# The last two tiles of a macaron layer: the residual added by VectorE, the stores issued by SyncE

### What does this kernel compute?

```python
x = x + 0.5 * ffn(layernorm(x), W_r, W_k, W_v, mu_r, mu_k)
x = x + attention(layernorm(x), w_q, w_k, w_v, w_o)      # causal; scores / sqrt(1024)
x = x + 0.5 * ffn(layernorm(x), W_r, W_k, W_v, mu_r, mu_k)

def ffn(x, W_r, W_k, W_v, mu_r, mu_k):
    x_prev = x shifted down by one row, first row zero
    xr = mu_r * x + (1 - mu_r) * x_prev
    xk = mu_k * x + (1 - mu_k) * x_prev
    r = sigmoid(xr @ W_r.T)
    return r * (square(relu(xk @ W_k.T)) @ W_v.T)
```

### What was edited?

Of the last block, tiles 0 and 1 stay as they were. The residual of tiles 2 and 3 is added by VectorE, and SyncE issues their stores. The last tile's values are computed one bank after the other, and its gate, addition and store go by halves of 512 columns. The wait for all stores moves to SyncE.

```diff
@@ fill_plan
             for k, (what, m) in enumerate(RV):
-                put((what, n, m), (4, 6, 0, 2)[k % 4], 2)
+                if n == 2 * NB - 1 and k == 7:
+                    put(("v", n, m, 0), 2)
+                    put(("v", n, m, 1), 3)
+                else:
+                    put((what, n, m), (4, 6, 0, 2)[k % 4], 2)
@@ sp_ffn2, after its loop
+        last = 4 * BLK[2 * NB - 1]
+        e.wait_ge(last_add, 1)
+        e.dma_start(out=rows(out_hbm, last + 2), in_=x2[2][:]).then_inc(last_st, 16)
+        for h in range(2):
+            e.wait_ge(last_add, 2 + h)
+            e.dma_start(out=rows(out_hbm, last + 3)[:, 512 * h:512 * h + 512],
+                        in_=x2[3][:, 512 * h:512 * h + 512]).then_inc(last_st, 16)
+        for m in range(4):
+            e.wait_ge(out_st[m], 16 * (NB if m < 2 else NB - 1))
+        e.wait_ge(last_st, 48)
@@ pool_ffn2
-            for m in range(4):
+            for m in range(4 if n < 2 * NB - 1 else 2):
                 pool_add(e, n, m)
-        for m in range(4):
-            e.wait_ge(out_st[m], 16 * NB)
@@
+    def pe_v_last(e):
+
+        for h in range(2):
+            b, f = wait_bank(e, ("v", 2 * NB - 1, 3, h))
+            for c in range(8):
+                t = e.matmul(bank(b), c3(F2["relu"])[:, c, 384:512], c3(F2["wv"], 1024)[:, c, 512 * h:512 * h + 512],
+                             start=(c == 0), stop=(c == 7))
+            t.then_inc(f, 1)
@@ pe_ffn
+            elif n == 2 * NB - 1 and m == 3:
+                pe_v_last(e)
             else:
                 pe_v(e, n, m)
@@ dve_ffn2
-            for m in range(1, 4):
+            for m in range(1, 4 if n < 2 * NB - 1 else 3):
                 dve_gate(e, n, m)
+        n = 2 * NB - 1
+        wait_emptied(e, ("v", n, 2))
+        e.wait_ge(x2_ld[2], 16 * NB)
+        e.tensor_add(x2[2][:], x2[2][:], F2["r"][0][:]).then_inc(last_add, 1)
+        wait_emptied(e, ("r", n, 3))
+        e.wait_ge(x2_ld[3], 16 * NB)
+        for h in range(2):
+            v, f = wait_filled(e, ("v", n, 3, h))
+            r, x = F2["r"][1][:, 512 * h:512 * h + 512], x2[3][:, 512 * h:512 * h + 512]
+            e.scalar_tensor_tensor(r, v, 0.5, r, ALU.mult, ALU.mult).then_inc(last_gate, 1)
+            e.wait_ge(last_gate, h + 1)
+            e.tensor_add(x, x, r).then_inc(last_add, 1)
```

More of the change, by code:

```diff
@@ L273, in build_program @@
         sem(n) for n in ("d_done", "xk_done", "xr_done", "edge_done", "sq_done", "add_done"))
+    last_gate, last_add, last_st = sem("last_gate"), sem("last_add"), sem("last_st")
     cm_done, nm_done, f_done, resc_done, ls_done, li_done, av_done = (
```

### Where does the old version spend its time?

One profiled execution on the slowest core, in us unless ns is written; L12 is line 12 of the kernel. 1 busy time (PEld: TensorE's weight loads), 2 busy tenths in 40 slices (PEclk: granted clock), 3 DMA queues, 4 the chain that ended last, 5 costly groups with the idle time before them and its releaser, 6 DMA issues.

```text
span 1509.6 us, 20360 instructions; the slowest of 8 cores (1500.2 to 1509.6 us)
## 1 busy us (share of the span) xinstructions
PE 1420.3 (94%) x6624; PEld 646.6 (43%) x6624; DVE 678.7 (45%) x1275; ACT 526.1 (35%) x856; POOL 362.8 (24%) x454
## 2 busy tenths in 40 slices
PE   5787999999799999999999999999996899999995
PEld 2333444444244444444444444444442344444442
DVE  5468888862210003433425434346445554454421
ACT  3454555544122224231323233232334233333330
POOL 4054554445200000000101101102123322333233
PEclk9988999999899999999999999999999999999998
DMA  8946655537910000443333535655569254334431
GB/s 176 190 121 159 162 165 142 141 89 141 208 15 1 0 0 15 103 102 80 89 92 87 121 82 128 133 121 141 133 141 289 84 141 125 113 122 127 140 112 56
DMA packets 209590, 173.14 MB, mean 115 GB/s; under 512 B 174656, under 2 KB 174656, under 8 KB 209488
## 3 DMA queue, kind: packets, MB, share of 16 engines
q1 hardware_dynamic: 183424, 92.05, 26.2%
q0 software_dynamic: 25600, 79.70, 19.6%
q10 hardware_dynamic: 464, 0.11, 0.0%
HBM read 92.38 MB, written 58.75 MB: 100 GB/s over the span
## 4 chain that ended last, share of the span: by engine, by line
PE 82%; DVE 5%; DMA 5%; issue 2%; ACT 2%; SPq 2%; POOL 1%; DVEq 0%; ACTq 0%; POOLq 0%
PE ps L728 14%; PE ps L585 14%; PE ps L747 13%; PE ps L598 12%; PE ps L591 11%; PE ps L707 7%; PE ps L716 7%; DMA K<-xn 3%; PE ps L697 3%; SPq L334 1%; DVE xk L816 1%; DVE xr L816 1%; DVE bn L788 1%; ACT xn L992 1%; DVE x L951 1%
## 5 line engine op out<-in xcount | busy, mean ns | idle before, releaser
L585 PE MATMUL ps<-xk,wk 128*128 128x512 bf16 x1024 | 231.5, 388 | 18.1 <-DVE r L860 13.0
L747 PE MATMUL ps<-V,pT 128*128 128x512 bf16 x1056 | 234.4, 380 | 8.1 <-DMA pT<-pc 6.8
L598 PE MATMUL ps<-wv,relu 128*128 128x512 bf16 x1024 | 228.7, 382 | 9.8 <-DVE r L860 9.8
L728 PE MATMUL ps<-K,Q 128*128 128x512 bf16 (+3 forms) x1152 | 233.1, 361 | 0.9 <-ACT Q L1114 0.9
L591 PE MATMUL ps<-wr,xr 128*128 128x512 bf16 x1024 | 226.5, 379 | 6.3 <-ACT relu L1017 3.2
L1092 ACT ACTIVATE pc<-ps,nmax 128x512 bf16<-128x512 f32 (+1 forms) x144 | 94.0, 653 | 338.7 <-DVE nmax L925 284.8
L585 PEld LDWEIGHTS ps<-xk,wk 128*128 128x128 bf16 x1024 | 101.7, 100 | 145.7 <-issue 30.2
L728 PEld LDWEIGHTS ps<-K,Q 128*128 128x128 bf16 x1152 | 110.5, 98 | 123.4 <-issue 1.8
L922 DVE TENSOR_REDUCE cmax<-ps 128x1 f32<-128x512 f32 (+1 forms) x144 | 93.0, 646 | 156.4 <-PE ps L728 151.3
L747 PEld LDWEIGHTS ps<-V,pT 128*128 128x128 bf16 x1056 | 102.4, 98 | 130.0 <-issue 9.8
L598 PEld LDWEIGHTS ps<-wv,relu 128*128 128x128 bf16 x1024 | 100.6, 98 | 133.0 <-issue 14.1
(11 more groups left out here) (57 smaller groups left out, 1064.2 us busy)
## 6 DMA issues: line engine op xcount, KB each, us to landing
x<-S_x SPq DMA_DIRECT2D x64, 512.0 KB, 4.0
xs<-x SPq DMA_DIRECT2D x32, 512.0 KB, 4.9
S_x<-xs POOLq DMA_DIRECT2D x32, 512.0 KB, 3.5
S_x<-x POOLq DMA_DIRECT2D x32, 512.0 KB, 3.6
out<-x POOLq DMA_DIRECT2D x32, 512.0 KB, 3.4
S_n<-xn POOLq DMA_DIRECT2D x32, 256.0 KB, 3.5
wk<-wk POOLq DMA_DIRECT2D x16, 256.0 KB, 4.1
wr<-wr POOLq DMA_DIRECT2D x16, 256.0 KB, 7.7
```

What stands on the lines that cost most here:

```text
L585: return e.matmul(bank(b), c3(F["wk"], 1024)[:, c, 128 * oc:128 * oc + 128], c3(F["xk"])[:, c, :], start=(c == 0), stop=(c == 7))
L598: t = e.matmul(bank(b + h), c3(F["relu"])[:, c, 128 * m:128 * m + 128], c3(F["wv"], 1024)[:, c, 512 * h:512 * h + 512], start=(c == 0), st ...
L728: t = e.matmul(bank(p)[:, 0:w], q3[:, k, 128 * (i % 4):128 * (i % 4) + 128], K[:, c, k, 0:w], start=(k == 0), stop=(k == 7 and c < len(wid ...
L747: t = e.matmul(bank(p + h), c3(pT[g % RING], 128)[:, j, :], V[:, 4 * c + j, 512 * h:512 * h + 512], start=(a == 0 and j == 0), stop=(a == ...
```

### How fast was the old version?

| what | value |
|---|---|
| time, median of 3 runs | 1542.98 us (1510.27 to 1660.49) |
| the profiled execution's own time | 1511.1 us |
| span of the profiled execution, slowest core | 1509.6 us (cores: 1500.2 to 1509.6) |
| PE busy | 1420.3 us (94%) |
| DVE busy | 678.7 us (45%) |
| POOL busy | 362.8 us (24%) |
| granted TensorE clock, slowest core | 0.980 |
| chain that ended last | PE 82%, DVE 5%, DMA 5%, issue 2%, ACT 2%, SPq 2%, POOL 1% |

### Did it help?

New time over old: 0.9919, so faster.

The changed kernel took 1498.74 us (median of 4 runs, 1498.53 to 1500.27). The median of before over the 4 runs of that comparison, 1527.67 us, holds executions that were disturbed; the ratio leaves them out and is 0.9919 with a 95% interval of 0.9895 to 0.9943. That is a real gain of 0.8%, some 12 us, inside the 2% either way to which the prediction gave a chance of 0.93, but nearly five times the 2.5 us that it forecast.

The account below looks back on a forecast made before the run. TensorE was taken to bound the kernel almost to its end. A last store issued 2.8 us earlier, less 0.3 us for its landing, gave 2.5 us gained of 1510: 1508 us predicted, range 1502 to 1544 us.

Parts of the forecast that it names:

- nothing but the end changes: Whole kernel: TensorE's matmuls stay as many as they were; only what follows the last matmul can shorten.
- the time falls by less than 2%: Whole kernel: 2.5 us gained of 1510, or 0.2%; chance of staying within 2% either way 0.93.
- a fixed close: After the last store's landing: 8.5 to 9 us in which no row shows work, taken to stay.
- the chain up to the last issue: After the last matmul: last store issued at about 1494.3 us instead of 1497.09 us, 2.8 us earlier.
- The halves of the gate: Last tile: gate and addition of each half cost about 0.65 us each, the second half ending at 1494.2 us.
- the landing: Last store, issue to landing: SyncE's loads are slower than GpSimd's stores, but half the bytes; 0.3 us taken off the gain.
- The strongest way to a slower time: SyncE's two half stores run one after the other at 4.9 us each, giving 1514 us; slower by over 2%: 0.03.

### Why was the prediction right in kind and wrong in size?

**The main cause of the gain.** Every engine closes its program with an instruction named DRAIN. GpSimd's takes 9.2 to 9.3 us from the moment GpSimd has done its last work or wait, and before the change that moment was the landing of the very last store. The change takes GpSimd's work and waits out of the end: its last issue is over at 1485.5 us, the DRAIN runs beside the last matmuls and ends at 1494.8 us, and the end is set by SyncE's store, landed at 1498.4 us. Putting only the final wait back on GpSimd, with every addition and store as changed, lengthened the part behind the last addition from 2.4 to 11.7 us and left a ratio of 0.9972 to before where the change has 0.9919. Adding a single GpSimd instruction of 0.10 us after the last addition did nearly the same (9.8 us, ratio 0.9968).

**Right: that nothing but the end changes, and that the time falls by less than 2%.** TensorE's busy time stayed within 1.6 us of 1420.3 us, and the 12.7 us that the profile shows all lie behind the last matmul.

**Wrong: the step that took the 8.5 to 9 us behind the last landing as "a fixed close".** The forecast read that no row shows work there and carried those microseconds over unchanged. From the landing at 1500.1 us to the end at 1509.6 us they were 9.5 us, and all but 0.3 us of them are one instruction, GpSimd's DRAIN of 9.207 us, fixed in length but not in place: it can lie beside other work. A sequencer's closing instruction is not counted as busy and the chain of waits ended at the last store issue, so neither showed it; the rows of the program's closing line did. Moving only the final wait from GpSimd to SyncE in the old kernel already cut the part behind the last issue's start from 12.5 to 10.0 us, because the DRAIN then ran beside the landing. The one time measured of that kernel, 1513.34 us against a median of 1512.28 us, does not show this, as its slowest core ended its matmuls 4.7 us later than in the profile before.

**Nearly right: the chain up to the last issue.** The forecast had it 2.8 us shorter. From the end of the last matmul to the start of the last issue it was 1497.09 - 1492.41 = 4.7 us and is now 1496.4 - 1494.23 = about 2.1 us (SyncE's last issue takes 0.34 us and ends at 1494.98 + 1.72 = 1496.70 us), so some 2.5 us shorter. The halves of the gate took 0.68 us and those of the addition 0.69 us, where 0.65 us had been estimated.

**Wrong in sign, by about a microsecond: the landing.** 0.3 us was taken off because SyncE's loads of 512 KB land after 4.0 to 4.9 us. SyncE's stores at the end were quicker than its loads, whose times are medians over the whole kernel: 512 KB landed 2.7 us after its issue where GpSimd's landed after 3.0 us, and the last half, 256 KB, after 2.0 us. That gives back 1.0 us instead of costing 0.3. The Trainium skill, "DMA: Bandwidth & Descriptors", section "Latency and other measured facts", gives SyncE's path a first byte after about 0.6 us and GpSimd's after about 1 us, 0.4 us apart; the 0.3 us between the two stores of 512 KB lie near that, though no row here shows a first byte. What makes the 0.3 us was not tested: the issue itself also takes 0.34 us on SyncE and 0.57 us on GpSimd. Chain and landing together are 2.5 + 1.0 = 3.5 us of the 12.7; the other 9.2 us are the DRAIN.

**The strongest way to a slower time did not occur.** The two half stores were feared to run one after the other at 4.9 us each; they landed 2.1 and 2.0 us after their issues, which lay 1.4 us apart (together these span 1.72 us, and each is about 0.34 us long).

**What stays open.** What GpSimd does in these 9.2 us was not shown, nor whether the DRAIN would be as long in a kernel whose GpSimd issues no DMA at all; neither was tried. The runs show only that its length, 9.2 to 9.3 us behind GpSimd's last work or wait, does not depend on whether the last thing was a wait, a store, an addition or a memset.

### What carries over to other kernels?

Look at each engine's closing instructions before calling the end of a span fixed: read the profile's rows of the line that closes the program, not only the chain. An engine whose closing DRAIN runs on long after its work, here GpSimd alone, should get its last instruction and its last wait at least that long before the end, here 9.3 us, and a cheap closer such as SyncE (7 ns) should do the final waits. Taking only part of its late work away brings little: with SyncE's stores alone, and GpSimd's additions kept, the old kernel's tail fell only from 17.2 to 13.5 us, and one late instruction of 0.10 us was enough to bring the DRAIN back to the end.

### What did the runs show of the hardware that was not expected?

GpSimd's closing DRAIN lasted 9.207 us before the change on all 8 cores, and 9.289 us with the changed kernel's wait on GpSimd. When it was reached while a GpSimd instruction was still running, it took that long beyond it: 9.814 us over a store issue of 0.57 us, 9.426 us over a memset of 0.10 us. It did not wait for data to land. Of the other engines SyncE's took 7 to 136 ns over all cores and runs, VectorE's 0.70 to 1.24 us, ScalarE's 1.03 to 1.04 us and TensorE's 4.08 us. Those of VectorE, ScalarE and TensorE started while the engine was still at work and ended with it: before the change, on the slowest core, within 0.1 us of the last gate (1493.75 us), the last sigmoid (1486.68 us) and the last matmul (1492.41 us). So a long DRAIN is no cost by itself; what GpSimd's adds is the 9.2 us after its engine was done.

The Trainium skill, "VectorE: DVE Perf Modes", section "The DRAIN you can't avoid", says that the DRAINs which the runtime puts into a program's preamble and postamble are about 12 ns on all five engines. The DRAINs measured here stand at a line of the kernel itself, so they may be of another kind: SyncE's 7 ns are of that size, GpSimd's 9.2 us are not, and for this kernel the measurement decides.

After the change GpSimd was out of work at 1485.5 us and its DRAIN still had only 3.6 us to spare: had GpSimd kept one more tile of the last four, whose store it issued until 1493.58 + 0.57 = 1494.15 us in the kernel before (1.7 us behind the last matmul), the DRAIN by these numbers would again have ended the span. That is worked out and was not run.
